# Other places for tanh and for the quantisation of h in a chain that runs inside an attention, and own banks, tiles and places for its last three batches

## The chip, the cores and the metric

The kernel runs on the 8 cores of one Trainium2 chip. Each core has its own 8 of the 64 batches and all weights, and the cores don't talk to each other. On a core, TensorE (PE in the profile) multiplies, VectorE (DVE), ScalarE (ACT) and GpSimd (POOL) do the rest, and SyncE (SP) issues the loads and stores. Each engine takes its instructions strictly in the order of the program; engines wait for each other by semaphores. Matmuls write to PSUM, 8 banks of 512 fp32 numbers on each of 128 partitions. The metric is the device time of the slowest core in microseconds (us).

## The reference

Eight layers follow each other on x (64 batches of 128 tokens of width 128): four pairs of a cross attention with 16 heads and a feed-forward layer. Only the last two layers matter here. The last attention (latents) takes the normalised context and the twice normalised x together as keys and values. The last layer works in blocks of 16 numbers that are rounded to a grid of four-bit floats and scaled back, for the weights and for both inputs:

```python
def fp4_quant_dequant(x):
    xb = x.reshape(shape[:-1] + (shape[-1] // BLOCK, BLOCK))
    scale = jnp.maximum(jnp.max(jnp.abs(xb), axis=-1, keepdims=True) / 6.0, jnp.float32(1e-12))
    xn = xb / scale
    idx = jnp.searchsorted(_MID, jnp.abs(xn))
    return (_GRID[idx] * jnp.sign(xn) * scale).reshape(shape)

def _L3_ffn_ref(x, w_gate, w_up, w_down):      # 352 inner columns
    gate = fp4_linear(x, w_gate)
    y = fp4_linear(x, w_up)
    h = jax.nn.silu(gate) * y
    return fp4_linear(h, w_down)

x = x + _L3_xattn_ref(ctx_1024, mask_BxS2_bf1, _layernorm(x, axis=-1), ...)
x = x + _L3_ffn_ref(_layernorm(x, axis=-1), ...)
```

## The kernel before

Everything stays in fp32. x lives in SBUF (`k.x`, in the profile `x_all`), one tile of 128x128 a batch. Each layer is a function (`attention`, `experts`, `quantised` and so on) that gives a step per engine; `build` writes the steps of all layers out one after the other.

The last attention has `G*NB+3 = 35` steps: batch b's four groups of heads are steps 4b to 4b+3. In one step TensorE multiplies queries and keys of this step into banks 0 and 1 (L266 for the mask, L272), transposes the probabilities of two steps ago (L294, banks 2 and 3) and multiplies them with the values (L321, L322, bank 4); projections for the next batch (L216 to L225) and the output projection (L234) go through banks 6 and 7. VectorE takes the row maximum (L628), turns it into a bias (`minus_peak`, L637), and later forms the reciprocal of the sums (L539) and scales the probabilities (L542). ScalarE does the four exponentials of a step (L463) and copies results out of PSUM (L434, L440, L450 and others). The output projection of batch b comes in step 4b+8, and x of that batch is then ready for the last layer (L507). In steps 32 to 34 no scores are left.

The last layer, `quantised`, has no phase of its own before x is there; it is a guest of the attention. Its chain for one batch has 37 links, and each batch's links count up one of two semaphores (`chain0`, `chain1`, by b % 2). The links are, in order: STATS, MOMENTS (VectorE), VARIANCE, ROOT (GpSimd), NORMED, ten quantising operations QX to QX+9, XT (transpose), XT_OUT (copy), GATE (matmul), TANH (ScalarE), SILU (VectorE), UP (matmul), H (VectorE), ten quantising operations QH to QH+9 of 352 columns, HT (three transposes), HT_OUT (two copies), Y (three matmuls), ADDED (VectorE). silu is formed with tanh, and every operation waits for all links before it (`after`). In the profile the operations of `Quantiser.step` have lines L1506 to L1526 with tile names `part_qx...` and `part_qh...`; the last gives `part_xq` or `part_hq`. XT is L1740, GATE and UP are L1742, HT is L1745, Y is L1748, TANH is L1758, SILU is L1710, H is L1712, ADDED is L1714.

Where a link stands is fixed by four tables (`VECTOR_AT`, `TENSOR_AT`, `SCALAR_AT`, `POOL_AT`): a pair (step from the batch's start, gap in that step). The attention calls the guest in the gaps of its own steps: VectorE has six a step, TensorE four, ScalarE three, GpSimd two. For ScalarE gap 0 is at the step's start, gap 1 behind the first evacuations, gap 2 just ahead of the four exponentials. For TensorE gap 0 lies between the two halves of the transposes, gap 2 ahead of scores and value products, gap 3 at the end. For VectorE gap 0 and 1 are around the scaling of the probabilities, gap 2 is ahead of the maximum, gap 3 behind it, gap 4 behind `minus_peak`, gap 5 at the end.

Batch b starts at step 4b+8, when its x is ready; the last one at step 35, one behind the attention's end. All batches but the last use bank 5 for every product (GATE, then UP, overwrite each other, so UP waits for SILU); the last uses bank 0. Tiles exist twice. QX+6 to QX+9 run on GpSimd for the first six batches, on VectorE for the last two. After the attention's 35 steps, eight steps of the chain alone follow.

## Time and profile before

| what | value |
|---|---|
| median of 3 runs | 811.03 us (809.21 to 812.82) |
| the profiled execution | 808.94 us |
| its span, slowest core | 807.4 us |
| spans of the eight cores | 802.2 to 807.4 us |
| TensorE busy | 714.0 us, 88% |
| VectorE busy | 484.6 us, 60% |
| ScalarE busy | 385.1 us, 48% |
| GpSimd busy | 129.5 us, 16% |
| mean granted clock of TensorE, slowest core | 0.959 |

The span is the time from the first to the last instruction of a core; the execution's own time has 1.5 us around it. The profile's page cuts the span in 40 slices of 20 us and gives each engine's busy share in tenths. The trace behind it gives for each instruction its start and length and what ended the idle time before it. The last attention begins near 541 us of the span, its first links of the guest near 600, and its last output projection ends near 768. [...]

### The profile page before, as it was taken

The page shows a single profiled execution, that of the slowest core. Times are in us where ns is not written, and L with a number is a line of the kernel's source. Part 1 is how long each engine was busy: PE and PEld are TensorE (multiplying, and loading weights), DVE is VectorE, ACT ScalarE, POOL GpSimd, SP SyncE. Part 2 cuts the span into 40 slices and gives each one's busy share as a digit, 9 for nine tenths or more (in the row PEclk, how much of TensorE's full clock was granted, in tenths as well). Part 3 has the DMA queues.
Part 4 walks back from the last instruction along what each step waited for, and adds up shares of the span by engine and source line. Part 5 has one row for each costly group of instructions (what it writes and reads, how often), then busy time and mean ns, then how long its engine had stood idle before and what let it go on. Part 6 is the DMA issues. An engine that isn't in the chain of part 4 may idle for free.

```text
span 807.4 us, 18389 instructions; the slowest of 8 cores (802.2 to 807.4 us)
## 1 busy us (share of the span) xinstructions
PE 714.0 (88%) x5769; PEld 601.3 (74%) x5769; DVE 484.6 (60%) x1385; ACT 385.1 (48%) x982; POOL 129.5 (16%) x214
## 2 busy tenths in 40 slices
PE   4998999889999899999999996988999898888733
PEld 2776999777887799998887874776777766766612
DVE  2897467798888476663434335743454665665552
ACT  2676333265656322224333423445877766666400
POOL 3210242200000122210000015620001111110100
PEclk9999799999999999999999998998999999999965
DMA  8920000000000110000000000000000000000000
GB/s 209 334 101 2 2 1 2 2 1 2 1 2 2 47 60 1 3 1 2 2 1 2 1 1 1 2 1 0 2 1 2 1 1 9 1 1 9 1 7 6
DMA packets 4373, 16.72 MB, mean 21 GB/s; under 512 B 684, under 2 KB 3309, under 8 KB 3514
## 3 DMA queue, kind: packets, MB, share of 16 engines
q1 hardware_dynamic: 4138, 15.48, 5.9%
q8 instruction: 51, 0.84, 0.4%
q14 instruction: 40, 0.33, 0.1%
q10 hardware_dynamic: 144, 0.08, 0.1%
HBM read 15.03 MB, written 0.52 MB: 19 GB/s over the span
## 4 chain that ended last, share of the span: by engine, by line
PE 68%; DVE 11%; issue 11%; ACT 5%; POOL 2%; DVEq 1%; DMA 0%; POOLq 0%; ACTq 0%
PE banks L1096 8%; PE banks L294 5%; PE banks L1108 4%; PE banks L234 4%; PE banks L773 4%; PE banks L816 3%; PE banks L216 3%; PE banks L272 3%; PE banks L223 3%; PE banks L220 2%; PE banks L317 2%; PE banks L1307 2%; PE banks L321 2%; PE banks L793 2%; PE banks L252 2%
## 5 line engine op out<-in xcount | busy, mean ns | idle before, releaser
L1096 PE MATMUL banks<-part_xn_t,w 128*128 128x128 f32 x768 | 103.9, 280 | 0.3 <-DVE part_h L1195 0.3
L1096 PEld LDWEIGHTS banks<-part_xn_t,w 128*128 128x128 f32 x768 | 95.5, 196 | 1.2 <-issue 1.2
L64 POOL TENSOR_SCALAR rstd<-moments 128x1 f32<-128x1 f32 x64 | 12.2, 190 | 470.6 <-DVE moments L58 470.3
L1108 PE MATMUL banks<-w,part_h 128*128 128x128 f32 x512 | 74.7, 279 | 0.1
L294 PE MATMUL banks<-constants,part_probs 128*77 128x128 f32 (+1 forms) x512 | 74.0, 281 | 0.2 <-issue 0.2
L294 PEld LDWEIGHTS banks<-constants,part_probs 128*77 128x77 f32 (+1 forms) x512 | 61.8, 151 | 9.6 <-issue 7.7
L628 DVE TENSOR_REDUCE part_peak<-banks 128x4 f32<-128x820 f32 (+1 forms) x48 | 44.9, 936 | 34.7 <-PE banks L272 28.7
L1108 PEld LDWEIGHTS banks<-w,part_h 128*128 128x128 f32 x512 | 64.8, 192 | 1.0 <-issue 0.2
L987 POOL TENSOR_TENSOR r_ex<-constants,r_shifted 128x8 f32<-128x8 f32 (+1 forms) x24 | 50.0, 2082 | 77.8 <-DVE r_shifted L983 77.8
L1208 DVE SCALAR_TENSOR_TENSOR x_all<-banks,part_gates,x_all 128x128 f32<-128x128 f32 x128 | 44.4, 346 | 21.9 <-PE banks L1108 16.8
L463 ACT ACTIVATE part_probs<-banks,part_minus_peak 128x205 f32<-128x205 f32 x128 | 53.3, 433 | 3.3 <-DVE part_minus_peak L637 3.2
L1159 ACT ACTIVATE part_silu<-banks 128x256 f32<-128x256 f32 x64 | 24.5, 383 | 52.4 <-PE banks L1096 46.0
L434 ACT ACTIVATE part_probs_t<-banks 77x512 f32<-77x512 f32 x64 | 37.9, 592 | 21.4 <-PE banks L294 21.2
L542 DVE TENSOR_TENSOR part_probs<-part_probs,part_recip 128x820 f32<-128x820 f32 (+1 forms) x48 | 45.0, 938 | 3.4
L440 ACT ACTIVATE part_probs_t<-banks 77x512 f32<-77x512 f32 (+1 forms) x64 | 38.0, 594 | 6.4 <-PE banks L294 6.4
L66 POOL TENSOR_TENSOR rstd<-rstd,constants 128x1 f32<-128x1 f32 x64 | 36.7, 573 | 10.1 <-POOL rstd L64 0.9
L816 PEld LDWEIGHTS banks<-v,part_probs_t 78*128 78x128 f32 x256 | 32.2, 192 | 7.4 <-issue 7.4
L450 ACT ACTIVATE w<-banks 128x256 f32<-128x256 f32 x32 | 12.3, 385 | 42.8 <-PE banks L322 42.8
L272 PE MATMUL banks<-part_k_t,part_q_t 64*128 64x205 f32 x256 | 32.5, 373 | 0.0
L816 PE MATMUL banks<-v,part_probs_t 78*128 78x65 f32 x256 | 32.2, 269 | 0.0
L216 PE MATMUL banks<-kv,w 128*128 128x205 f32 x128 | 30.0, 358 | 0.7 <-DVE x_all L1416 0.7
L1195 DVE TENSOR_TENSOR part_h<-banks,part_silu 128x256 f32<-128x256 f32 x64 | 26.9, 421 | 6.1 <-ACT part_silu L1159 5.2
(236 smaller groups left out, 1558.0 us busy)
## 6 DMA issues: line engine op xcount, KB each, us to landing
w<-in_w SPq DMA_DIRECT2D x1, 3076.0 KB, 24.1
w<-in_w SPq DMA_DIRECT2D x1, 2064.0 KB, 12.3
w<-in_w SPq DMA_DIRECT2D x1, 2060.0 KB, 14.7
w<-in_w SPq DMA_DIRECT2D x1, 2049.5 KB, 28.8
w<-in_w SPq DMA_DIRECT2D x1, 2049.0 KB, 9.2
w<-in_w SPq DMA_DIRECT2D x1, 1160.0 KB, 30.5
x_all<-in_x SPq DMA_DIRECT2D x4, 128.0 KB, 7.4
out_x<-x_all SPq DMA_DIRECT2D x4, 128.0 KB, 1.7
```

The lines of the kernel that those rows point to most:

```text
L216: last = nc.tensor.matmul(bank[:, j * NK:(j + 1) * NK], wk[:, ch * 128:(ch + 1) * 128], keys, start=True, stop=True)
L272: last = nc.tensor.matmul(score[:, r, c * NK:(c + 1) * NK], q_t[par][rows, ch * S:(ch + 1) * S], k_t[par][rows, ch * NK:(ch + 1) * NK], st ...
L294: last = nc.tensor.transpose(pt[part][0:height, j * 128:(j + 1) * 128], p[:, r, keys], k.ident)
L440: nc.scalar.activation(probs_t[0:height, 1, :], pt[1][0:height, :], ACT.Copy).then_inc(t1_free, 1)
L463: last = nc.scalar.activation(p[:, r, c * NK:(c + 1) * NK], score[:, r, c * NK:(c + 1) * NK], ACT.Exp, bias=minus_peak[:, h:h + 1], scale= ...
L542: nc.vector.tensor_tensor(p, p, recip[0][:, :].rearrange("p (r s) -> p r s", r=2).unsqueeze(3).to_broadcast([S, 2, SL, NK]), ALU.mult).the ...
L628: nc.vector.tensor_reduce(peak[:, :].rearrange("p (r s) -> p r s", r=2), heads_of(raw, NK), AX, ALU.max).then_inc(peak_done, 1)
L816: last = nc.tensor.matmul(pv[:, r, c * VD:(c + 1) * VD], probs_t[gg][:, r, c * S:(c + 1) * S], v[vp][:, gg * HG + 2 * c + r, :], start=Tru ...
L987: self.nc.gpsimd.tensor_tensor(self.ex, self.k.euler[:, 0:1].to_broadcast([128, self.e]), self.shifted, ALU.pow).then_inc(self.r.ex_ready, 1)
L1096: last = nc.tensor.matmul(up[n % UPS][:, j * 128:(j + 1) * 128], w_in[:, col:col + 128], xn_t[b % 2][:, :], start=True, stop=True)
L1108: last = nc.tensor.matmul(down[m % 2][:, i * 128:(i + 1) * 128], h[m % 4][:, (2 * i + c) * 128:(2 * i + c + 1) * 128], w_out[:, (u * PER + ...
L1208: nc.vector.scalar_tensor_tensor(out=row, in0=down[m % 2][:, i * 128:(i + 1) * 128], scalar=gates[bb % 2][:, e:e + 1], in1=row, op0=ALU.mu ...
```

## The change

It leaves all arithmetic as it is and moves links.

- For all batches: TANH goes from the start of step 5 to step 4, gap 2, ahead of that step's exponentials; H goes from (5, 3) to (5, 1), and QH to QH+9 each to an earlier gap, the last from (6, 5) to (6, 4).
- Tables per batch (`vector_at`, `tensor_at`, `scalar_at`, `pool_at`) replace the common ones, with entries of their own for the last three. Batch 5 (`NB - 3`) does its quantisation of h within step 5, with UP in front of the second half of the transposes. Batch 6 is one to two steps earlier; its QX+6 to QX+9 go to GpSimd. Batch 7 starts at 4b+8 = 36 as the others would, but its first links stand in step 34. After the attention four steps of the chain alone follow, not eight.
- Batch 7 has a third set of tiles and a third chain semaphore. Batches 6 and 7 use banks 0 and 2, and for UP banks 1 and 3 (`bank_up`). For these two, UP waits only for GATE, TANH for UP, SILU for TANH (`before_op`).

The diff, cut where code only takes the new helper's name:

```diff
@@ -1649,57 +1649,88 @@
-    ON_POOL_BEFORE = NB - 2
...
-                 QX + 6: (2, 2), QX + 7: (2, 3), QX + 8: (2, 4), QX + 9: (2, 5), SILU: (5, 0), H: (5, 3),
...
+                 SILU: (5, 0), H: (5, 1), QH: (5, 2), QH + 1: (5, 3), QH + 2: (5, 4), QH + 3: (5, 5), QH + 4: (5, 5), QH + 5: (6, 0),
...
-    SCALAR_AT = {XT_OUT: (4, 1), TANH: (5, 0), HT_OUT: (7, 1)}
+    SCALAR_AT = {XT_OUT: (4, 1), TANH: (4, 2), HT_OUT: (7, 1)}
...
+    vector_at, tensor_at, scalar_at, pool_at = ([dict(x) for _ in range(NB)] for x in (VECTOR_AT, TENSOR_AT, SCALAR_AT, POOL_AT))
...
+    tensor_at[NB - 3] |= {GATE: (4, 2), UP: (5, 0), HT: (6, 0), Y: (6, 3)}
...
+    tensor_at[NB - 1] |= {XT: (0, 0), GATE: (0, 1), UP: (0, 1), HT: (2, 0), Y: (2, 1)}
...
+    chain = [sem(f"chain{i}") for i in range(3)]
...
+    def own(b):
+
+        return 2 if b == NB - 1 else b % 2
 
     def start(b):
-        return 4 * b + 8 if b < NB - 1 else HOST_STEPS
+        return 4 * b + 8
...
+    def before_op(engine, b, op):
+
+        late = {UP: TANH, TANH: SILU, SILU: UP} if b >= NB - 2 else {}
+        after(engine, b, late.get(op, op))
...
     def bank(b):
-        return k.psum[:, 5 if b < NB - 1 else 0, :]
+        return k.psum[:, 5 if b < NB - 2 else 2 * (b - NB + 2), :]
+
+    def bank_up(b):
+        return bank(b) if b < NB - 2 else k.psum[:, 2 * (b - NB + 2) + 1, :]
...
+        elif op == UP:
+            if b >= NB - 2:
+                for signal, value in prev.released[2 * (b - NB + 2) + 1]:
+                    pe.wait_ge(signal, value)
+            last = nc.tensor.matmul(bank_up(b)[:, 0:F], xq_t[t][:, :], w_up, start=True, stop=True)
...
-    me.heads, me.steps = 0, start(NB - 1) + 8 - HOST_STEPS
+    me.heads, me.steps = 0, start(NB - 1) + 3 - HOST_STEPS
```

How instructions stand now, at two places with two engines each. In the steady part first ScalarE, from batch 2's step 4 to its step 5 (host steps 20 and 21): `part7_silu0` is written by TANH, the L463 row is the four exponentials. Before:

```order
L410 ACTIVATE part6_v1<-banks 77x512
L463 ACTIVATE part6_probs0,part6_total<-banks,part6_minus_peak 128x205 x4
L1758 ACTIVATE part7_silu0<-banks 128x352
L434 ACTIVATE part6_probs_t<-banks 77x512
L412 ACTIVATE w1<-banks 128x512
L440 ACTIVATE part6_probs_t<-banks 128x512
```

and with the change:

```order
L410 ACTIVATE part6_v1<-banks 77x512
L1794 ACTIVATE part7_silu0<-banks 128x352
L463 ACTIVATE part6_probs0,part6_total<-banks,part6_minus_peak 128x205 x4
L434 ACTIVATE part6_probs_t<-banks 77x512
L412 ACTIVATE w1<-banks 128x512
L440 ACTIVATE part6_probs_t<-banks 128x512
```

TANH and the four exponentials of the step have changed places; the copies behind them stand as they did.

Then VectorE, in batch 2's step 5 (and batch 3's step 1, as two chains run interleaved); `part7_silu0`, `part7_h0` and `part7_qh0` belong to batch 2, `part7_qx1` to batch 3. Before:

```order
L1506 TENSOR_REDUCE part7_qx1_peak<-part7_xn1 128x8
L539 RECIPROCAL part6_recip0<-part6_total 128x4
L542 TENSOR_TENSOR part6_probs0<-part6_probs0,part6_recip0 128x820
L1508 TENSOR_SCALAR part7_qx1_scale<-part7_qx1_peak 128x8
L1510 RECIPROCAL part7_qx1_inverse<-part7_qx1_scale 128x8
L628 TENSOR_REDUCE part6_peak<-banks 128x4
L1712 SCALAR_TENSOR_TENSOR part7_h0<-banks,part7_silu0 128x352
L1513 TENSOR_SCALAR part7_qx1_inverse<-part7_qx1_inverse 128x8
L637 TENSOR_SCALAR part6_minus_peak<-part6_peak 128x4
L1506 TENSOR_REDUCE part7_qh0_peak<-part7_h0 128x22
L72 TENSOR_SCALAR xn<-x_all,moments,rstd 128x128
L56 BN_STATS stats<-xn 128x6
```

and with the change:

```order
L1506 TENSOR_REDUCE part7_qx1_peak<-part7_xn1 128x8
L539 RECIPROCAL part6_recip0<-part6_total 128x4
L542 TENSOR_TENSOR part6_probs0<-part6_probs0,part6_recip0 128x820
L1743 SCALAR_TENSOR_TENSOR part7_h0<-banks,part7_silu0 128x352
L1508 TENSOR_SCALAR part7_qx1_scale<-part7_qx1_peak 128x8
L1506 TENSOR_REDUCE part7_qh0_peak<-part7_h0 128x22
L1510 RECIPROCAL part7_qx1_inverse<-part7_qx1_scale 128x8
L628 TENSOR_REDUCE part6_peak<-banks 128x4
L1508 TENSOR_SCALAR part7_qh0_scale<-part7_qh0_peak 128x22
L1513 TENSOR_SCALAR part7_qx1_inverse<-part7_qx1_inverse 128x8
L637 TENSOR_SCALAR part6_minus_peak<-part6_peak 128x4
L1510 RECIPROCAL part7_qh0_inverse<-part7_qh0_scale 128x22
```

H and the first operation of its quantisation (`qh0_peak`) now stand ahead of the maximum (L628), and the operations of the two batches alternate.

At the end, TensorE from the last value products to the end; hq1 is batch 5's, xq0 and hq0 are batch 6's, and batch 7's tiles have number 1 before and 2 after. Before:

```order
L234 MATMUL banks<-w2,w1 128x128 x8
L1745 MATMUL banks<-constants,part7_hq1 128x128 x2
L1745 MATMUL banks<-constants,part7_hq1 96x128
L1748 MATMUL banks<-w7,part7_hq_t1 128x128 x3
L1740 MATMUL banks<-constants,part7_xq0 128x128
L1742 MATMUL banks<-w7,part7_xq_t0 128x352 x2
L1740 MATMUL banks<-constants,part7_xq1 128x128
L1745 MATMUL banks<-constants,part7_hq0 128x128 x2
L1745 MATMUL banks<-constants,part7_hq0 96x128
L1742 MATMUL banks<-w7,part7_xq_t1 128x352
L1748 MATMUL banks<-w7,part7_hq_t0 128x128 x3
L1742 MATMUL banks<-w7,part7_xq_t1 128x352
```

and with the change:

```order
L234 MATMUL banks<-w2,w1 128x128 x8
L1781 MATMUL banks<-constants,part7_hq1 128x128 x2
L1781 MATMUL banks<-constants,part7_hq1 96x128
L1771 MATMUL banks<-constants,part7_xq0 128x128
L1773 MATMUL banks<-w7,part7_xq_t0 128x352
L1778 MATMUL banks<-w7,part7_xq_t0 128x352
L1784 MATMUL banks<-w7,part7_hq_t1 128x128 x3
L1771 MATMUL banks<-constants,part7_xq2 128x128
L1773 MATMUL banks<-w7,part7_xq_t2 128x352
L1778 MATMUL banks<-w7,part7_xq_t2 128x352
L1781 MATMUL banks<-constants,part7_hq0 128x128 x2
L1781 MATMUL banks<-constants,part7_hq0 96x128
```

The transpose, GATE and UP of batch 6 now stand ahead of Y of batch 5 (L1784, L1748 before), and XT, GATE and UP of batch 7 ahead of HT of batch 6.

Then VectorE at the same place, into the chains of batches 6 and 7; L507 is the attention's last add, L1714 (L1745 now) is ADDED. Before:

```order
L1524 TENSOR_TENSOR part7_qx0_ratio<-part7_qx0_ratio,part7_qx0_magic 128x128
L1526 TENSOR_TENSOR part7_hq1<-part7_qh1_ratio,part7_qh1_scale 128x352
L1526 TENSOR_TENSOR part7_xq0<-part7_qx0_ratio,part7_qx0_scale 128x128
L1714 TENSOR_TENSOR x_all<-x_all,banks 128x128
L1704 BN_STATS part7_stats1<-x_all 128x6
L1706 BN_AGGR part7_moments1<-part7_stats1 128x2
L1708 TENSOR_SCALAR part7_xn1<-x_all,part7_moments1,part7_rstd1 128x128
L1506 TENSOR_REDUCE part7_qx1_peak<-part7_xn1 128x8
L1508 TENSOR_SCALAR part7_qx1_scale<-part7_qx1_peak 128x8
L1510 RECIPROCAL part7_qx1_inverse<-part7_qx1_scale 128x8
```

and with the change:

```order
L507 TENSOR_TENSOR x_all<-x_all,banks 128x128
L1735 BN_STATS part7_stats2<-x_all 128x6
L1737 BN_AGGR part7_moments2<-part7_stats2 128x2
L1739 TENSOR_SCALAR part7_xn2<-x_all,part7_moments2,part7_rstd2 128x128
L1506 TENSOR_REDUCE part7_qx2_peak<-part7_xn2 128x8
L1508 TENSOR_SCALAR part7_qx2_scale<-part7_qx2_peak 128x8
L1510 RECIPROCAL part7_qx2_inverse<-part7_qx2_scale 128x8
L1513 TENSOR_SCALAR part7_qx2_inverse<-part7_qx2_inverse 128x8
L1515 TENSOR_TENSOR part7_qx2_ratio<-part7_xn2,part7_qx2_inverse 128x128
L1745 TENSOR_TENSOR x_all<-x_all,banks 128x128
L1518 TENSOR_SCALAR part7_qx2_magic<-part7_qx2_ratio 128x128
L1741 SCALAR_TENSOR_TENSOR part7_silu0<-part7_silu0,banks 128x352
```

Batch 7's first links stood behind batch 5's add (the first `x_all` row of before); now they stand behind the attention's last add and run on until batch 5's add, which is the L1745 row between `qx2_ratio` and `qx2_magic` of batch 7.

## Rows read from the trace of the kernel before

**Rows 1.** The page: its first line and the granted clock in 40 slices.
```profile
span 807.4 us, 18389 instructions; the slowest of 8 cores (802.2 to 807.4 us)
...
PEclk9999799999999999999999998998999999999965
```

**Rows 2.** Groups by line, TensorE, 540 to 769: count, busy us, mean ns, idle before.
```profile
L1742 PE MATMUL banks<-w,part_xq_t 128*128 128x352 f32 x24 | 9.6, 482 | 5.6 <-DVE part_silu L1710 5.6
...
L1745 PE MATMUL banks<-constants,part_hq 128*128 128x128 f32 (+1 forms) x15 | 2.6, 282 | 9.2 <-DVE part_hq L1526 9.2
```

**Rows 3.** Timeline, TensorE: start, length, engine, line, what, count, idle before and releaser.
```profile
683.85 0.83 PE L1742 MATMUL banks<-w,part_xq_t 128*128 128x352 f32 x2 [1.01 <-DVE part_silu L1710]
...
695.76 0.52 PE L1745 MATMUL banks<-constants,part_hq 128*128 128x128 f32 x3 [2.07 <-DVE part_hq L1526]
...
708.73 0.76 PE L1742 MATMUL banks<-w,part_xq_t 128*128 128x352 f32 x2
...
712.34 0.83 PE L1742 MATMUL banks<-w,part_xq_t 128*128 128x352 f32 x2 [1.01 <-DVE part_silu L1710]
713.01 0.30 PE L266 MATMUL banks<-mrow,ones 128*128 128x154 bf16 x2
...
714.13 0.45 PE L321 MATMUL banks<-part_probs_t,part_v 77*64 77x128 f32 x4
```

**Rows 4.** Timeline, ScalarE, 709 to 713.
```profile
709.48 0.42 ACT L463 ACTIVATE part_probs<-banks,part_minus_peak 128x205 f32<-128x205 f32 x1
...
711.11 0.46 ACT L1758 ACTIVATE part_silu<-banks 128x352 f32<-128x352 f32 x1
...
712.41 0.62 ACT L440 ACTIVATE part_probs_t<-banks 128x512 f32<-128x512 f32 x1
```

**Rows 5.** Timeline, VectorE, 683 to 696: reciprocal after b2's UP, last operation of hq.
```profile
684.27 0.17 DVE L539 RECIPROCAL part_recip<-part_total 128x4 f32<-128x4 f32 x1
...
695.08 0.54 DVE L1526 TENSOR_TENSOR part_hq<-part_qh_ratio,part_qh_scale 128x352 f32<-128x352 f32 x1
```

**Rows 6.** Timeline, VectorE: an independent neighbour, then a dependent one.
```profile
771.70 0.53 DVE L1526 TENSOR_TENSOR part_hq<-part_qh_ratio,part_qh_scale 128x352 f32<-128x352 f32 x1 [0.25 <-issue]
772.14 0.28 DVE L1526 TENSOR_TENSOR part_xq<-part_qx_ratio,part_qx_scale 128x128 f32<-128x128 f32 x1
...
794.59 0.52 DVE L1712 SCALAR_TENSOR_TENSOR part_h<-banks,part_silu 128x352 f32<-128x352 f32 x1 [1.77 <-PE banks L1742]
795.22 0.52 DVE L1506 TENSOR_REDUCE part_qh_peak<-part_h 128x22 f32<-128x352 f32 x1
```

**Rows 7.** Timelines of ScalarE, TensorE and VectorE, 761 to 769.
```profile
762.17 0.47 ACT L1758 ACTIVATE part_silu<-banks 128x352 f32<-128x352 f32 x1 [0.41 <-PE banks L1742]
...
763.41 0.83 PE L1742 MATMUL banks<-w,part_xq_t 128*128 128x352 f32 x2 [0.46 <-DVE part_silu L1710]
...
768.07 0.29 DVE L507 TENSOR_TENSOR x_all<-x_all,banks 128x128 f32<-128x128 f32 x1 [1.84 <-PE banks L234]
```

**Rows 8.** Timeline, GpSimd: first and last of four quantising operations of one batch.
```profile
747.78 0.65 POOL L1520 TENSOR_SCALAR part_qx_magic<-part_qx_magic 128x128 f32<-128x128 f32 x1 [9.76 <-DVE part_qx_magic L1518]
...
749.88 0.57 POOL L1526 TENSOR_TENSOR part_xq<-part_qx_ratio,part_qx_scale 128x128 f32<-128x128 f32 x1
```

**Rows 9.** Timelines of the last 32 us: TensorE, ScalarE, VectorE.
```profile
776.19 0.45 PE L1740 MATMUL banks<-constants,part_xq 128*128 128x128 f32 x1 [0.54 <-DVE x_all L1714]
777.16 1.51 PE L1742 MATMUL banks<-w,part_xq_t 128*128 128x352 f32 x2 [0.52 <-ACT part_xq_t L1756]
...
778.77 0.47 ACT L1758 ACTIVATE part_silu<-banks 128x352 f32<-128x352 f32 x1 [1.75 <-PE banks L1742]
...
790.51 1.48 PE L1748 MATMUL banks<-w,part_hq_t 128*128 128x128 f32 x6
...
800.26 0.87 PE L1745 MATMUL banks<-constants,part_hq 128*128 128x128 f32 x3 [5.78 <-DVE part_hq L1526]
...
803.64 0.29 DVE L1714 TENSOR_TENSOR x_all<-x_all,banks 128x128 f32<-128x128 f32 x1 [3.53 <-PE banks L1748]
```

More of the change, by code:

```diff
@@ L1689, in quantise @@
             after(engine, b, first)
-        last = quant[b % 2].step(engine, i, out[b % 2][:, :], src[b % 2][:, :], base(b) + first, on_pool)
+        last = quant[own(b)].step(engine, i, out[own(b)][:, :], src[own(b)][:, :], base(b) + first, on_pool)
         if i == LAST:
@@ L1717, in pool_op @@
     def pool_op(pool, b, op):
-        t = b % 2
+        t = own(b)
         if QX <= op <= QX + LAST:
@@ L1728, in tensor_op @@
     def tensor_op(pe, b, op):
-        t = b % 2
-        after(pe, b, op)
+        t = own(b)
+        before_op(pe, b, op)
         if op == XT:
@@ L1734, in tensor_op @@
                 pe.wait_ge(k.apart.copied, k.apart.COPIES[6])
-            elif b < NB - 1:
+            elif b < NB - 2:
                 after(pe, b - 1, LINKS)
             else:
-                for signal, value in prev.released[0]:
+                for signal, value in prev.released[2 * (b - NB + 2)]:
                     pe.wait_ge(signal, value)
             last = nc.tensor.transpose(bank(b)[:, 0:128], xq[t][:, :], k.ident)
-        elif op in (GATE, UP):
-            last = nc.tensor.matmul(bank(b)[:, 0:F], xq_t[t][:, :], w_gate if op == GATE else w_up, start=True, stop=True)
+        elif op == GATE:
+            last = nc.tensor.matmul(bank(b)[:, 0:F], xq_t[t][:, :], w_gate, start=True, stop=True)
+        elif op == UP:
[3 more added lines that the diff above has]
+            last = nc.tensor.matmul(bank_up(b)[:, 0:F], xq_t[t][:, :], w_up, start=True, stop=True)
         elif op == HT:
@@ L1752, in scalar_op @@
     def scalar_op(act, b, op):
-        t = b % 2
-        after(act, b, op)
+        t = own(b)
+        before_op(act, b, op)
         if op == XT_OUT:
@@ L1765, in vector_gap @@
         for b in range(NB):
-            for op, at in VECTOR_AT.items():
-                if at == (i - start(b), gap) and not (op in POOL_AT and b < ON_POOL_BEFORE):
+            for op, at in vector_at[b].items():
+                if at == (i - start(b), gap):
                     vector_op(dve, b, op)
@@ L1783, in pool_gap @@
         for b in range(NB):
-            for op, at in POOL_AT.items():
-                if at == (i - start(b), gap) and (op in (VARIANCE, ROOT) or b < ON_POOL_BEFORE):
+            for op, at in pool_at[b].items():
+                if at == (i - start(b), gap):
                     pool_op(pool, b, op)
```

47 lines of the change are left out of this document (30 added, 17 removed).

## The prediction, made before the changed kernel was run

> **What bounds the kernel now.** I read the page first, then the groups by line, then the timelines of single engines, then the order of the end. Batches are called b0 to b7, host steps are the 35 steps of the last attention, and "before" times are those of the trace. The span is 807.4 us; TensorE is granted its full clock (2.4 GHz) nearly everywhere and falls to half only in the last two slices of forty [rows 1]. In the last attention one batch takes 28.5 us, from one second gate/up matmul (UP) to the next (683.85 to 712.34 [rows 3]), and TensorE stands still only twice in it: 1.01 us before UP, which waits for silu, and 2.07 us before the transposes of hq (HT), which wait for the last quantising operation [rows 3]. Over the attention these two waits are 5.6 and 9.2 us [rows 2], five of the first at 1.0 and a shorter one, five of the second. So the steady part is bound by TensorE with two holes made by the chain. After x of b7 is there (768.07 [rows 7]), nothing hides the chains of b6 and b7: the last 39 us are one dependent walk over all engines at half clock, up to the last add at 803.64 [rows 9]. Both places are what the change touches.
>
> **Part 1, tanh ahead of the exponentials (b0 to b4, read at b3).** Before, tanh stood behind the four exponentials of its step at 711.11 [rows 4] and silu behind it, so UP began at 712.34 [rows 3]. Now tanh waits only for GATE, which ends at 708.73 + 0.76 = 709.49 [rows 3]; with 0.1 for the hop it begins at 709.6, silu at about 710.1, done by 710.7 with its hop. TensorE arrives at UP at 712.34 - 1.01 = 711.33, so that wait goes whole. What is queued behind the waiting tanh on ScalarE: the four exponentials. They began at 709.48 [rows 4] and now begin at 709.6 + 0.34 = 709.9, 0.45 later, and end at about 711.7. Who waits for them: the next scores, on TensorE at 713.01 - 1.01 = 712.0 [rows 3], so 0.2 us of cover is left there. The copies behind them come only about 0.1 later, as tanh and the exponentials only changed places: the second probability copy ended at 712.41 + 0.62 = 713.03 [rows 4], now 713.14, and with 0.14 for the hop holds the value products at 713.28, which TensorE could begin at 714.13 - 1.01 = 713.12 [rows 3]. So 0.16 of the 1.01 comes back. I take **0.85 us a batch**; ends: 0, if the exponentials or the copies are late by their whole cover, and 1.01.
>
> **Part 2, h and its quantisation one place earlier (read at b2).** VectorE does the same operations between the reciprocal at 684.27 and the end of hq at 695.08 + 0.54 = 695.62: 11.35 us with hardly a pause [rows 5]. The reciprocal itself is bound by the exponentials, 0.45 us after UP's start instead of 0.42, so nothing is won ahead of it. What changes is who stands beside whom: an operation that needs the one before it starts 0.1 after that one's end (0.52 long, next start after 0.63), an independent one starts 0.09 before the end (0.53 long, next start after 0.44) [rows 6]. The new order alternates the two chains better (no two of x's scale operations in a row; the last two of h have minus_peak between them). Adding every spacing of the new order by that rule gives 10.6 us, 0.76 less; some starts are late for no visible reason (0.25 in front of hq [rows 6]), and GpSimd's part runs beside it, so I take **0.55 us a batch** off the HT wait; ends 0 and 0.76. H now stands ahead of the peak and waits for UP: UP ends 0.8 after its start, VectorE comes to H 1.7 after it, so there is no new wait, and the peak waited for the scores anyway.
>
> For b0 to b3 that is 4 x (0.85 + 0.55) = 5.6 us. For b4 the last steps have no projections left, and the exponentials wait for minus_peak, behind h before. Without h (0.52 [rows 6]) in front of it minus_peak comes about half a microsecond earlier, and the scores of step 31 with it: 0.55. **Steady part: 6.2 us** (0 to 8).
>
> **Part 3, the end.** I walk it in before's clock and subtract the 6.2 at the end. b5: GATE moves ahead of the value products (which delays them by its 0.8 us), tanh stands behind the copy of their result. That copy ended at 762.17 - 0.41 = 761.76 [rows 7], now at 762.6, and tanh, which may start 0.1 before its neighbour's end, goes from 762.17 to 762.5. From tanh to UP took 763.41 - 762.17 = 1.24, so UP at 763.75, h at 764.7. UP now stands ahead of the second half of the transposes, of the value products and of the output projection of b7, whose add (768.07 before) becomes ready only near 769.8. But VectorE reaches it later still: between h and that add now stand b5's ten and b6's first six quantising operations, and the last of them starts at 764.7 + 5.7 = 770.4. (5.7 is what h to HT takes by itself, 800.26 - 794.59 [rows 6, 9]; b6's small operations fill its gaps.) GpSimd's four operations of b6: 0.4 to the first, then 749.88 + 0.57 - 747.78 = 2.67 [rows 8], so xq of b6 is transposed at 773.6. From transpose to GATE 777.16 - 776.19 = 0.97, GATE to its follower 1.61 and UP 1.5 (half clock) [rows 9]: 774.6, 776.2, done at 777.8. Y of b5 stands behind UP of b6 on TensorE and takes 1.48 [rows 9], so the add of b5 begins at 779.4.
> **A new wait**: that add now stands in b7's chain on VectorE, between its fifth and sixth quantising operation. b7's chain would be there at 770.6 + 3.8 = 774.4 and so waits about 5 us; its own late start costs nothing. Then five operations of b7 alternate with silu, h and three quantising ones of b6, by the spacing of rows 6 in 3.0 us to the transpose: 782.4. GATE 0.97 later, UP 1.7 later (it waits for GATE's end), tanh 1.61, h 1.2, HT 5.67, add 3.38 [rows 9]: 783.4, 785.1, 786.7, 787.9, 793.6, 797.0. To the span's end 807.4 - 803.64 = 3.76 [rows 1, 9]: 800.8, with 0.1 for b5's add within b7's chain 800.9. b6's own end (h at 780.2, hq done at 785.7, add near 790) lies beside it. **End: 6.5 us less.**
>
> **Sum.** 6.2 + 6.5 = 12.7. The profiled execution took 808.94 with a span of 807.4, 1.5 around it: 796.2. It lies 2.1 below the median of the three runs, 811.03, so I forecast 811.0 - 12.7 = **798.3 us**. The banks and tiles that b6 and b7 now have for themselves cost no instruction.
>
> **Rivals.** (A) The cover of the exponentials fails: tanh and exponentials on one in-order engine, scores only 0.2 behind. For: every term of part 1 sits within 0.2 of the next bound. Against: GATE ends 0.01 after the exponentials' old start. Then only about 1 us of the steady 6.2 is left: 803.5.
> (B) The end stays at full clock. Before, TensorE rests between short pieces there (5.78 us ahead of 800.26 [rows 9]) and has half clock: what takes 0.83 at 763.41 [rows 7] takes 1.51 at 777.16 [rows 9]. On the path lie GATE and UP of b6, Y of b5, and GATE, UP and Y of b7, six matmul groups at 0.7 each, HT with 0.35 and some 0.4 in small transposes, 5.0 in all: 793.3. For: fewer and shorter rests. Against: the wait of b7 leaves TensorE idle again between 779 and 782 and from 787 to 793.
> The Trainium skill's page "TensorE: Matmul & The Clock Gate" (What's actually happening) says that half clock is the resting state and that activity lifts it; by that rule the denser end would be this rival, and the trace agrees as far as the last slices being the idle ones.
> (C) b7's chain doesn't overlap b6's: if it went on only behind hq of b6 (785.7) it would end 5.3 later, 803.6. Against: the order of VectorE alternates them.
> (D) Slower: tanh holds the exponentials. It waits on ScalarE for GATE, and every exponential, copy and score behind it waits too. If GATE came w later than now, each of five batches would pay w - 1.2 against before; with the end's 6.5 it decides at w = 2.5, where the gain is gone (1.3 a batch is 6.5 over five), and w = 4 would give 811.0 + 5 x 2.8 - 6.5 = 818.5. The rows show w = 0.1.
> (E) The waits are not where the places say and nothing moves: 811.
>
> **How the numbers follow.** Forecast 0.64 (795.5 to 801.5: each term within its ends), A 0.12, B 0.11, C 0.05, D 0.03, E 0.05. The likeliest is 798.3. To leave out no more than two in ten the range takes in B's 793.3 and most of A and C: 793 to 804. A measurement here tells a difference above about 0.5%, 4 us; the forecast, A, B and C all lie beyond that: faster 0.92, same 0.05, slower 0.03.
>
> **What would show it.** In the profile after: UP of b0 to b3 without idle time before it, and silu without a wait for tanh; the HT wait of 2.07 down to about 1.5; one batch 27.1 us long instead of 28.5. At the end, an idle stretch of VectorE of about 5 us before b5's add, released by Y; HT of b7 about 14 after that add; last add near 791 from the span's start. Wrong would be: a new wait of the scores for the exponentials in every batch (A), a granted clock of 1.0 in the last slices (B), the long wait of VectorE elsewhere or missing.

## The result, and the profile after

The changed kernel takes **797.26 us** (median of five runs) against 810.61 us of the kernel before in the same series: 13.35 us less, ratio 0.9834 (95% interval 0.9818 to 0.9851). Forecast was 798.3, a gain of 12.7. Its profiled execution took 796.74 us. In some executions the cores of one die show a lower granted clock and the time is longer, up to 888 us; times of whole runs below are of the others, and where a profiled execution had such cores (end_only, two_chains, fill_end), single cores are picked from the rest.

The page of the kernel after, span and TensorE's clock, against [rows 1], and the spans of the cores:

```profile
span 795.2 us, 18390 instructions; the slowest of 8 cores (785.1 to 795.2 us)
...
PE 714.1 (90%) x5769; PEld 601.6 (76%) x5769; DVE 483.0 (61%) x1381; ACT 384.8 (48%) x982; POOL 132.9 (17%) x218
...
PEclk9999799999999999999999998999999999999885
```

```profile
core 0: 785.1 us, clock 0.973
core 1: 785.9 us, clock 0.969
...
core 3: 791.0 us, clock 0.970
core 4: 795.2 us, clock 0.962
```

The end is shorter and still not at full clock. New is the spread: 785 to 795 us over the cores, where it was 802 to 807. Part of it arises in the last attention, and the experiments explain that part: from its first scores to the last add the cores take 237.7 to 243.5 us, before 252.6 to 255.6. The cores also begin it at different times (542.4 to 549.7 us, before 543.0 to 548.2); why was not looked into.

Groups by line, TensorE, 540 to 765 of core 4, against [rows 2] (count, busy us, mean ns, idle before). A GATE or an UP is one matmul of the program and two records of the trace, so L1773 and L1778 have x12 for six batches:

```profile
L321 PE MATMUL banks<-part_probs_t,part_v 77*64 77x128 f32 x256 | 28.8, 293 | 3.5 <-ACT part_probs_t L440 3.4
L266 PE MATMUL banks<-mrow,ones 128*128 128x154 bf16 x64 | 9.8, 235 | 6.3 <-ACT part_probs L463 6.2
L1778 PE MATMUL banks<-w,part_xq_t 128*128 128x352 f32 x12 | 4.6, 466 | 1.0 <-DVE part_silu L1741 1.0
L1773 PE MATMUL banks<-w,part_xq_t 128*128 128x352 f32 x12 | 4.6, 465 | 1.0 <-ACT part_xq_t L1792 1.0
L1781 PE MATMUL banks<-constants,part_hq 128*128 128x128 f32 (+1 forms) x15 | 2.6, 282 | 5.8 <-DVE part_hq L1526 5.8
```

Two of these groups in the kernel before, core 7, 540 to 769:

```profile
L321 PE MATMUL banks<-part_probs_t,part_v 77*64 77x128 f32 x256 | 28.8, 294 | 1.7 <-ACT part_probs_t L440 1.7
L266 PE MATMUL banks<-mrow,ones 128*128 128x154 bf16 x64 | 9.8, 234 | 5.5 <-ACT part_probs L463 5.5
```

UP (L1778) waited 5.6 us for silu and now 1.0, all of it in b5. HT (L1781) waited 9.2 and now 5.8. Part comes back elsewhere: the value products (L321) wait 3.5 instead of 1.7 for the copies behind tanh (five new waits of 0.35, one in each of b0 to b4), the scores (L266) 6.3 instead of 5.5 for the exponentials, and GATE of b5, now early in its step, 1.0 for the copy of its x.

The end, TensorE of core 4, against [rows 7, 9] (start, length, line, idle before and releaser):

```profile
758.41 0.83 PE L1778 MATMUL banks<-w,part_xq_t 128*128 128x352 f32 x2 [1.01 <-DVE part_silu L1741]
...
768.10 0.30 PE L1771 MATMUL banks<-constants,part_xq 128*128 128x128 f32 x1 [2.27 <-POOL part_xq L1526]
768.92 1.51 PE L1773 MATMUL banks<-w,part_xq_t 128*128 128x352 f32 x2 [0.52 <-ACT part_xq_t L1792]
770.69 1.51 PE L1778 MATMUL banks<-w,part_xq_t 128*128 128x352 f32 x2 [0.26 <-PE banks L1773]
772.00 1.49 PE L1784 MATMUL banks<-w,part_hq_t 128*128 128x128 f32 x6
776.77 0.45 PE L1771 MATMUL banks<-constants,part_xq 128*128 128x128 f32 x1 [3.29 <-DVE part_xq L1526]
...
788.01 0.87 PE L1781 MATMUL banks<-constants,part_hq 128*128 128x128 f32 x3 [3.91 <-DVE part_hq L1526]
```

VectorE of the same core, the two waits and the last add:

```profile
769.30 0.34 DVE L1739 TENSOR_SCALAR part_xn<-x_all,part_moments,part_rstd 128x128 f32<-128x128 f32 x1 [3.11 <-POOL part_rstd L1756]
...
773.59 0.29 DVE L1745 TENSOR_TENSOR x_all<-x_all,banks 128x128 f32<-128x128 f32 x1 [2.30 <-PE banks L1784]
773.79 0.22 DVE L1518 TENSOR_SCALAR part_qx_magic<-part_qx_ratio 128x128 uint32<-128x128 uint32 x1
773.92 0.51 DVE L1741 SCALAR_TENSOR_TENSOR part_silu<-part_silu,banks 128x352 f32<-128x352 f32 x1
...
791.40 0.29 DVE L1745 TENSOR_TENSOR x_all<-x_all,banks 128x128 f32<-128x128 f32 x1 [3.54 <-PE banks L1784]
```

The forecast wait of about 5 us ahead of b5's add came as two: 3.11 us at b7's norm, whose root stood on GpSimd behind b6's four quantising operations, and 2.30 at the add.

**How the runs are compared.** Cores of one execution differ, since TensorE falls to half clock on some and not on others. So each core is measured from its first scores of the last attention (first L266) to its last add, and split at UP of b4 and of b5. Early in this attention some cores have 6.8 us at half clock (near 550 to 560) and others none; cores with this stretch are set beside cores with it. Behind UP of b4 no pair is alike, which matters below. Of the kernel before, core 7 is taken (first scores 548.23, UP of b4 740.16, UP of b5 763.41, last add 803.64), of the kernel after core 4:

| from first scores | UP of b4 | b4 to b5 | b5 to last add | all |
|---|---|---|---|---|
| before, core 7 | 191.94 | 23.24 | 40.2 | 255.4 |
| forecast, difference | -5.6 | -0.2 | -6.9 | -12.7 |
| after, core 4 | 184.66 | 25.71 | 33.0 | 243.4 |
| measured, difference | -7.28 | +2.47 | -7.2 | -12.0 |

The sum is within 0.7 us of the forecast, but its first two terms miss by 1.7 us one way and 2.7 the other; that they largely cancel is in part luck, as shown below.

### The profile page after: what moved, and what is told of

It reads as the page before. It is cut to its first block, busy times and chain, and to the rows that moved or that the text cites. A ratio compares the mean times of both kernels' runs of the same rounds, so it can differ in the third digit from the quotient of the medians.

```text
span 795.2 us, 18390 instructions; the slowest of 8 cores (785.1 to 795.2 us)
## 1 busy us (share of the span) xinstructions
PE 714.1 (90%) x5769; PEld 601.6 (76%) x5769; DVE 483.0 (61%) x1381; ACT 384.8 (48%) x982; POOL 132.9 (17%) x218
## 4 chain that ended last, share of the span: by engine, by line
PE 68%; issue 11%; DVE 11%; ACT 5%; POOL 3%; DVEq 1%; DMA 0%; ACTq 0%; POOLq 0%
PE banks L1096 8%; PE banks L294 5%; PE banks L1108 4%; PE banks L773 4%; PE banks L234 4%; PE banks L816 3%; PE banks L216 3%; PE banks L223 3%; PE banks L272 2%; PE banks L220 2%; PE banks L317 2%; PE banks L1307 2%; PE banks L793 2%; PE banks L757 2%; PE banks L252 2%
## 5 line engine op out<-in xcount | busy, mean ns | idle before, releaser
L628 DVE TENSOR_REDUCE part_peak<-banks 128x4 f32<-128x820 f32 (+1 forms) x48 | 44.8, 933 | 30.5 <-PE banks L272 26.1
L463 ACT ACTIVATE part_probs<-banks,part_minus_peak 128x205 f32<-128x205 f32 x128 | 53.3, 433 | 3.4 <-DVE part_minus_peak L637 3.4
L539 DVE RECIPROCAL part_recip<-part_total 128x8 f32<-128x8 f32 (+1 forms) x64 | 12.0, 187 | 33.2 <-ACT part_probs L463 31.1
L321 PE MATMUL banks<-part_probs_t,part_v 77*64 77x128 f32 x256 | 28.8, 293 | 3.5 <-ACT part_probs_t L440 3.4
L450 ACT ACTIVATE w<-banks 128x256 f32<-128x256 f32 x32 | 12.3, 383 | 38.6 <-PE banks L322 38.6
## 6 DMA issues: line engine op xcount, KB each, us to landing
w<-in_w SPq DMA_DIRECT2D x1, 1160.0 KB, 32.4
```

Of the source, the lines that this page charges most:

```text
L463: last = nc.scalar.activation(p[:, r, c * NK:(c + 1) * NK], score[:, r, c * NK:(c + 1) * NK], ACT.Exp, bias=minus_peak[:, h:h + 1], scale= ...
L628: nc.vector.tensor_reduce(peak[:, :].rearrange("p (r s) -> p r s", r=2), heads_of(raw, NK), AX, ALU.max).then_inc(peak_done, 1)
```

## The experiments

### Each part alone

**tanh_only**: the kernel before with tanh's new place for b0 to b4.

```diff
+    EARLY_TANH = {TANH: (4, 2)}
```

> The kernel before with one edit: TANH of batches 0 to 4 stands ahead of the exponentials (4, 2) and not behind them; everything else as before. My sum (UP no longer waits 1.01 us for silu, 0.16 of it comes back at the value products): 4 x 0.85 and about nothing for batch 4, 3.4 us faster, 0.42%. The waits of UP vanish, the waits of HT stay at 1.4 to 2.4 or grow a little, since TensorE is there 0.85 earlier and VectorE only bound by the exponentials. If that last is so, h and its quantisation don't come earlier by themselves, HT waits longer by what UP no longer waits and the gain is near 0. Rival A (the exponentials are held up and the scores wait): 0 to 1 us faster, with a new wait of L266 in every batch.

**h_only**: the kernel before with the new places of h and its quantisation for b0 to b4.

```diff
+    EARLY_H = {H: (5, 1), QH: (5, 2), ..., QH + 9: (6, 4)}
```

> The kernel before with the other half of the steady part: H and the ten quantising operations of batches 0 to 4 in their new places, TANH still behind the exponentials. My sum: 0.55 us a batch off the HT wait and 0.55 for batch 4, 2.8 us faster, 0.34%; the UP wait of 1.01 stays. H now waits for UP on VectorE, ahead of the maximum: UP is late here because silu is late, UP ends 0.8 after its start and VectorE comes to H after the scaling, 1.7 after UP's start, so no wait. Rival (no gain from other neighbours, only the number of operations counts): 0.

**steady_only**: both edits for b0 to b4, the old end.

> The kernel before with both edits of the steady part for batches 0 to 4, the last three batches and the end as before. My sum: 6.2 us faster, 0.76% (ratio 0.992), and the sum of tanh_only and h_only if the two are independent; the end from the last L507 add to the last add stays 35.5 us. Rival A: 1 us.

Measured from the first scores to UP of b4, which holds tanh's effect in five batches and h's in four, on cores with the same early stretch at half clock:

| | UP of b4 | against before |
|---|---|---|
| before (core 7) | 191.94 | |
| tanh alone (core 2) | 187.05 | -4.89 |
| h alone (core 5) | 189.68 | -2.26 |
| both (core 3) | 184.72 | -7.22 |
| changed kernel (core 4) | 184.66 | -7.28 |

The parts add up (7.15), and the end's edits do nothing ahead of UP of b4. **tanh**: no wait is left at UP in any of the five batches, the first batch wins 1.15 to 1.21, and from one UP to the next it is 27.2 us instead of 28.15 (0.89 to 0.96 a batch, forecast 0.85). The 0.85 was 1.01 less 0.16 that comes back at the value products; 0.35 comes back there, and HT's wait, which the sum left alone, falls by 0.17 (1.71 to 1.54). **h**: HT's waits go from 1.71, 1.72 and 2.07 to 1.12, 1.14 and 1.49, and from one UP to the next 0.47 to 0.59 a batch are won, 0.56 in the mean (forecast 0.55). UP of b4 itself, TensorE:

```profile
740.16 0.83 PE L1742 MATMUL banks<-w,part_xq_t 128*128 128x352 f32 x2 [1.12 <-DVE part_silu L1710]
```
```profile
732.34 0.76 PE L1745 MATMUL banks<-w,part_xq_t 128*128 128x352 f32 x2
```

The first is of the kernel before, the second of tanh_only: b4's wait, 1.12 us, was there and went too. As whole kernels, 804.1 (tanh, one run), 806.7 (h, the median of four) and 803.8 (both, the lower of two; the other took 812.2) stand beside 809.2 to 810.1 of before; one core decides these, so they are coarser than the stretches.

One stage on, at the scores of step 31, the two no longer stand as forecast: tanh alone has them 4.56 us sooner than before (forecast 3.4), h alone 1.84 (forecast 2.75), both together 6.50 (forecast 6.2). Of what h had won at UP of b4 half a microsecond is gone, and none was added for b4: the scores of step 30 wait longer for the exponentials (2.07 us in h_only, 1.62 before). And those of step 31 had no idle time before them in the kernel before, so minus_peak was not what held them.

**end_only**: the changed kernel with the old places for b0 to b4.

```diff
-SCALAR_AT = {XT_OUT: (4, 1), TANH: (4, 2), HT_OUT: (7, 1)}
+SCALAR_AT = {XT_OUT: (4, 1), TANH: (5, 0), HT_OUT: (7, 1)}
+scalar_at[NB - 3] |= {TANH: (4, 2), HT_OUT: (6, 1)}
```

(and h and its quantisation as before).

> The changed kernel with batches 0 to 4 in their old places (tanh behind the exponentials, h at (5, 3)), the last three batches as changed. My sum: 6.5 us faster than before, 0.8% (ratio 0.992), with the VectorE wait ahead of batch 5's add. Steady and end together give 12.7 to 13.4 if they are independent. Rival: the end needs the time that the steady part frees; then less than 4 us here and more than 6.5 between steady_only and the changed kernel.

From the first scores to the last add 245.2 us (core 0) against 252.6 of core 6 of the kernel before, a pair whose clock falls at the same place up to UP of b5 (near 691 only): **-7.4**. From UP of b4 to UP of b5 it is 22.04 instead of 21.69, 0.35 more (forecast 0.34 for the end's edits), and from there to the last add 32.4 instead of 40.2. So part 3 did what was walked, and 0.9 us more; 0.6 of that is clock: core 4 of the changed kernel needs 33.0 us here with TensorE at half clock from 10.2 us behind UP of b5 on, while this core changes between the two levels until 17.9 us behind it. Whole runs took 802.2 and 811.5.

### What the waits of the end are worth

**y_early**: Y of b5 ahead of b6's transpose on TensorE.

```diff
-tensor_at[NB - 3] |= {GATE: (4, 2), UP: (5, 0), HT: (6, 0), Y: (6, 3)}
+tensor_at[NB - 3] |= {GATE: (4, 2), UP: (5, 0), HT: (6, 0), Y: (6, 1)}
```

> The changed kernel with Y of b5 ahead of the transpose of b6's xq on TensorE instead of behind UP of b6. In the trace after, VectorE stands 2.30 us before b5's add for it. My theory: the stall goes, but silu of b6, which stands behind that add, then waits for its tanh (done at 772.76, silu began at 773.92), so only about 1.07 us come through to b7's chain: the stretch from the attention's last add (L507) to the last add of all goes from 26.2 to about 25.2 us. Rival: the whole stall was on the path, 23.9. Second rival: nothing, since GATE and UP of b6 now stand behind Y (1.49 us at half clock, from about 766.6) and lose what the stall gives back, 26.2.

Measured: 26.2 to 25.1 us, as the theory said. The add is no longer waited for, and silu behind it waits 1.24 us for tanh instead.

**x6_on_vector**: b6's last four operations on x on VectorE.

```diff
-pool_at[NB - 2] |= {QX + 6: (1, 1), QX + 7: (1, 1), QX + 8: (1, 1), QX + 9: (1, 1)}
+vector_at[NB - 2] |= {QX + 6: (2, 0), QX + 7: (2, 0), QX + 8: (2, 1), QX + 9: (2, 2)}
+pool_at[NB - 2] = {VARIANCE: (0, 1), ROOT: (0, 1)}
```

> The changed kernel with the last four quantising operations of b6's x on VectorE instead of GpSimd. In the trace after, they take 2.38 us on GpSimd (765.47 to 767.85) and the root of b7, which stands behind them there, holds b7's norm on VectorE for 3.11 us. My theory: on VectorE the four take about 1.3 us beside the last add's small operations, xq of b6 is transposed 0.9 us earlier, everything behind it too, and the 3.11 us wait goes; but it was covered by the wait for Y behind it, so the stretch from L507 to the last add loses 0.9 and no more: 26.2 to 25.3. Rival: the 3.11 us were on the path, 23.1. Rival on the other side: the four delay L507 itself and b7's norm, 26.5 or more.

Measured: 26.2 to 25.2 on core 5, and the norm's wait falls from 3.11 to 0.56. So at most 1.0 of the 2.6 us came through, and the wait was covered, as the theory said. The size agrees in part by luck: the transpose of b6's xq comes only 0.47 us earlier, and the rest of the 0.96 is clock, as more of b6's GATE and of b5's Y ran at full clock here than on core 4 of the changed kernel; cores 0 and 7, at half clock from 764 on, win 0.35 from UP of b5 to the last add. On cores whose output projection ran at half clock the gain is gone (238.2 to 238.5 over the whole stretch against 238.1): there VectorE waits for that projection, with the four operations queued behind. Core 2:

```profile
758.93 0.22 DVE L1518 TENSOR_SCALAR part_qx_magic<-part_qx_ratio 128x128 uint32<-128x128 uint32 x1
759.80 0.29 DVE L507 TENSOR_TENSOR x_all<-x_all,banks 128x128 f32<-128x128 f32 x1 [0.65 <-PE banks L234]
760.01 0.22 DVE L1520 TENSOR_SCALAR part_qx_magic<-part_qx_magic 128x128 f32<-128x128 f32 x1
```

**b7_ahead**: b7's quantisation of x ahead of b6's silu, b5's add behind.

```diff
-QX + 5: (-1, 0), QX + 6: (-1, 1), QX + 7: (-1, 2), QX + 8: (-1, 3), QX + 9: (-1, 4)
+QX + 5: (-1, 0), QX + 6: (-1, 0), QX + 7: (-1, 0), QX + 8: (-1, 0), QX + 9: (-1, 0)
-... QH + 9: (5, 5), ADDED: (7, 0)}
+... QH + 9: (5, 5), ADDED: (7, 4)}
```

> The changed kernel with two edits of VectorE's order: b5's add behind b6's fourth operation on h instead of inside b7's quantisation of x, and b7's last five quantising operations all ahead of silu of b6. TensorE's order stays. My theory: b7's xq is done by about 773.0 instead of 776.5, the transpose of it then waits for Y on TensorE (done 773.5), GATE of b7 comes 3.2 us earlier, and with the two chains of h beside one another the last add comes about 3 us earlier: from L507 to the last add 26.2 to 23.2. Rival: the two chains of h now meet on VectorE and cost one another what was won, so that under 1 us remains, 25.5 or more.

Measured: 26.2 to 23.6 (core 6, half clock at the same places as core 4 above), forecast 23.2. XT of b7 follows Y without a pause and its GATE comes 3.4 us earlier; 0.8 of that is lost again between UP and HT of b7 (9.25 us instead of 8.47), where the two chains of h stand side by side.

**two_chains**: x6_on_vector and b7_ahead together, Y of b5 behind UP of b7 and its add behind b6's chain, and the two chains of h one operation each in turn.

> The edits of the two kernels before it together, with Y of b5 behind UP of b7 on TensorE, its add behind the whole chain of b6, and the chains of h of b6 and b7 alternating on VectorE. Walked on the trace after: xq of b6 transposed at 767.3, UP of b6 at 769.8, b7's xq done at 770.8, its transpose behind UP of b6 at 771.4, GATE 772.4, UP 774.1, h of b7 777.0 to 777.2, its transposes 5.0 to 5.6 later at 782.5, last add 786 instead of 791.4: from L507 to the last add 26.2 to 21. Rival: VectorE becomes the bound between 772 and 783, since it has 24 operations of two chains there, about 10.5 us with their gaps, and GATE of b7 meets tanh and Y of b6: 22.5 to 24.

Measured: 22.1 to 22.2 on all eight cores, between forecast (21) and rival (22.5 to 24): b6's steps were 0.3 later than walked, b7's up to its h 0.6 to 0.8, and from its h to its HT it took 6.15 us instead of 5.0 to 5.6, since b6's operations stand between. One whole run took 792.1 us.

### What the clock is worth

**fill_end**: transposes of a constant, with no use for the result, in TensorE's rests of the end.

```diff
+def fill(n):
+    if n:
+        for signal, value in prev.released[7]:
+            nc.tensor.wait_ge(signal, value)
+    for _ in range(n):
+        nc.tensor.transpose(k.psum[:, 7, 0:128], k.ident, k.ident)
+FILL_OP = {(6, XT): 16, (6, GATE): 3, (7, XT): 26, (7, GATE): 3, (6, Y): 5, (7, HT): 30, (7, Y): 5}
```

> The changed kernel, with transposes of a constant into an unused bank in TensorE's rests of the end: 16 ahead of the transpose of b6's xq, 3 ahead of each GATE, 26 ahead of b7's transpose, 5 ahead of Y of b6 and b7, 30 ahead of HT of b7. They compute nothing that is used. Each takes about 0.12 us at full clock (16 matmuls of line 234 took 2.02), 0.23 at half, so at full clock they fit into the rests (2.27, 3.29, 3.91 us). This measures rival B of the prediction, whose price was 5.0 us. If activity lifts the clock and the price is right, the stretch from UP of b5 to the last add falls from 33.0 to about 28 us, and GATE takes 0.83 instead of 1.51. If the clock stays at half whatever TensorE does, the fillers overrun their rests: 34 to 37. If the clock rises but the walk is held by VectorE more than I counted, 29 to 31.

TensorE of core 0, which in every other stretch is like core 4 above (L1784 is GATE, L1789 UP, L1767 the fillers):

```profile
766.24 1.91 PE L1767 MATMUL banks<-constants 128*128 128x128 f32 x16
768.68 0.30 PE L1782 MATMUL banks<-constants,part_xq 128*128 128x128 f32 x1 [0.53 <-POOL part_xq L1526]
...
769.50 0.83 PE L1784 MATMUL banks<-w,part_xq_t 128*128 128x352 f32 x2 [0.17 <-ACT part_xq_t L1803]
770.58 0.83 PE L1789 MATMUL banks<-w,part_xq_t 128*128 128x352 f32 x2 [0.26 <-PE banks L1784]
...
785.11 0.52 PE L1792 MATMUL banks<-constants,part_hq 128*128 128x128 f32 x3 [0.80 <-DVE part_hq L1526]
```

GATE and UP take 0.83 us again, and from UP of b5 to the last add it is **28.45 us instead of 32.99**, on all eight cores. This is rival B's world, and its price was 4.5 (forecast 5.0). Whole runs took 792.7 and 792.9. The Trainium skill's page "TensorE: Matmul & The Clock Gate" (What's actually happening) says that half clock is the resting state and activity releases it; this pair of traces agrees. The fillers do useless work and pay for themselves because the engine rests there anyway.

**fill_all**: fillers in the rests of steps 30 to 34 too, `(4, HT): 11, (5, GATE): 7, (5, UP): 7, (5, HT): 6` and 12 ahead of the scores of step 30.

> The same, and fillers in the rests of the last attention's final steps as well: 12 ahead of the scores of step 30 (rest of 1.89 us), 11 ahead of HT of b4 (1.67), 7 ahead of GATE and UP of b5, 6 ahead of its HT. In the trace after, every core has a stretch at half clock there (6.8 us on cores 3 and 4, 3.4 on core 6), in front of UP of b5. If rests of under 2 us bring it about, it goes, and UP of b4 to UP of b5 falls from 25.7 us (22.8 to 23.8 on other cores) to about 22; the end as in the run before, so 8 us in all on cores like core 4. If the rests have nothing to do with it, 22.8 to 25.7 as before, or longer by overruns.

UP of b4 to UP of b5: 22.75 to 22.77 us on every core (about 22 expected), against 25.71. So 2.95 us of the 25.71 are the price of a stretch at half clock there. It depends on where the stretch lies: cores 0 to 2 of the changed kernel have it 7 us earlier and take 23.79, and core 6, with 3.4 us of it, takes 22.76, as HT of b4 waits 0.14 there in place of 1.67. The windows of TensorE in the changed kernel, core 4 (busy time by engine, and granted clock third from the end):

```profile
744.00:746.00 2.00, 1.53 (x12) 1.08 (x11) 0.92 (x2) 2.00 (x9) 0.00 (x0) 0.67 0.01 4
746.00:748.00 2.00, 2.00 (x18) 1.52 (x15) 1.05 (x2) 0.27 (x2) 0.00 (x0) 0.50 0.00 0
748.00:750.00 2.00, 2.00 (x14) 1.67 (x12) 0.41 (x2) 0.84 (x4) 0.00 (x0) 0.50 0.00 0
750.00:752.00 2.00, 2.00 (x14) 2.00 (x13) 0.29 (x1) 1.60 (x7) 0.00 (x0) 0.63 0.00 0
```

Seven of eight cores of the changed kernel have 6.8 us at half clock there, behind rests of 1.89 and 1.67 us (737 to 744); in the kernel before, five had 3.4 us near 750 and three none there. With fillers no core falls. The whole is 235.9 us from first scores to last add, 7.5 less than the changed kernel (8 expected); whole runs 789.8 and 790.6.

Fillers are not needed to read the price. Up to UP of b5 the program of y_early is that of the changed kernel, and its core 7 kept full clock there by itself; in the kernel before, core 1 did. UP of b4 and of b5, y_early, core 7:

```profile
732.61 0.76 PE L1778 MATMUL banks<-w,part_xq_t 128*128 128x352 f32 x2
...
755.37 0.83 PE L1778 MATMUL banks<-w,part_xq_t 128*128 128x352 f32 x2 [1.01 <-DVE part_silu L1741]
```

and the kernel before, core 1:

```profile
738.74 0.83 PE L1742 MATMUL banks<-w,part_xq_t 128*128 128x352 f32 x2 [1.12 <-DVE part_silu L1710]
...
760.43 0.83 PE L1742 MATMUL banks<-w,part_xq_t 128*128 128x352 f32 x2 [0.46 <-DVE part_silu L1710]
```

At full clock it is 22.76 with the change and 21.69 before, so only 1.4 of the 2.47 us by which this stretch grew on core 4 are clock (2.95 now, 1.55 before); the other 1.07 are there at full clock too.

**two_full**: two_chains with fillers.

> The kernel with both chains side by side (from UP of b5 to the last add 28.9 us), with fillers as in the run before, fitted to its rests: 13 ahead of b6's transpose, 10 ahead of b7's, 22 ahead of HT of b6, 8 ahead of HT of b7. At full clock GATE and UP of both, and Y, HT of b7 lie on the path: four times 0.7, 0.7 and 0.35, minus what VectorE takes for both chains, so 25 to 26. If the clock stays at half: 30 or more. The whole would be about 3.5 us below the run with both chains and some 8 us below the changed kernel, if full clock holds from step 30 on.

From UP of b5 to the last add 26.8 us (25 to 26 expected), whole runs 787.7 and 787.9: 28.9 less 2.1, where 2.9 to 3.9 were expected. VectorE, with two chains of h, is the bound there now: HT of b6 and b7 still wait 0.86 and 1.10 us for it.

**two_full_start**: and 17 fillers in the rest of 2.61 us ahead of the second scores of the attention.

```diff
+        if layer == 3 and i == 1:
+            take(pe, 4)
+            for _ in range(17):
+                nc.tensor.transpose(pv[:, 0:128], k.ident, k.ident)
```

> The kernel with both chains and fillers, and 17 fillers more in the rest of 2.61 us that TensorE has ahead of the second scores of the last attention, into the bank of the value products, which nothing uses yet. In the run before it three cores of eight (1, 3 and 7) had 6.8 us at half clock from 548 to 556, behind that rest, and took 234.4 us from the first scores to the last add where the other five took 231.5. If the rest brings the fall about, no core falls there and all take 231.5 (a core that has its fall ahead of the first scores as well); the slowest core gains up to 2.9 us. If the fall comes at its own times whatever TensorE does at 547, some cores keep it and 234.4. If the fillers delay the scores (17 at 0.12 us are 2.0 of the 2.61 us), all cores take more than 231.5.

```profile
core 0: 778.4 us, clock 0.995
...
core 6: 785.2 us, clock 0.982
core 7: 778.7 us, clock 0.995
```

All eight cores take 231.5 us from first scores to last add, and none falls at 548 to 556; the fillers cost the scores nothing. The slowest core, 6, has its half-clock stretch at 538 to 545, ahead of this attention. Whole runs took 785.6, 786.8 and 788.0 us: ratio to before 0.971 (0.9686 to 0.9734). It leaves no work out and is faster than both kernels.

From the first scores to the last add, cores with a stretch at half clock early in the attention, and without:

| | with | without |
|---|---|---|
| before | 255.3 to 255.6 | 252.6, 253.9 |
| after | 243.4 to 243.5 | 237.7 to 238.1 |
| two_chains | 239.3, 239.4 | 235.3 to 235.4 |
| fill_end | 238.9 to 239.1 | 234.2 |
| fill_all | 235.9 | 233.1 |
| two_full | 234.3 to 234.5 | 231.4 to 231.6 |
| two_full_start | none | 231.5 |

## Why the prediction came out, point by point

- **Part 1**, 0.85 a batch for b0 to b3: 0.89 to 0.96 measured, 1.2 in the first. The chain of reasons held (UP of b0 to b3 without idle time; tanh ends before TensorE is there). Inside the 0.85 two sizes were off and cancel: 0.35 comes back at the value products, not 0.16, and HT's wait falls by 0.17. "Silu without a wait for tanh" failed: it still waits 4.7 us over five batches (12.3 before), at no cost, as TensorE is not there yet. The number of batches was mis-sized as well. The sum gave b4 only h's half microsecond, though its UP waited as the others' did, and tanh moves there too: 4.9 us instead of 3.4 at UP of b4, 4.6 at the scores of step 31.
- **Part 2**, 0.55 a batch: 0.56 alone. The spacing of dependent and independent neighbours on VectorE gave 0.76; the stretch from the reciprocal to the end of hq went from 11.35 to 10.75 us, 0.6 less. The 0.55 itself was a judgement between 0 and 0.76, and that it fits to 0.01 is luck.
- **b4, 0.55 sooner**: failed. It rested on scores that wait for minus_peak behind h, and those of step 31 waited for nothing. h alone brought them 1.84 us sooner, not 2.75. The total at these scores still fits, 6.56 us sooner with the change against 6.2 forecast, because what tanh brings in b4 was left out and what h brings was put too high: luck.
- **23.0 us from UP of b4 to UP of b5**: failed. It took 25.71, 2.7 too much, of which 1.4 are clock and 1.3 are not. The clock: "full clock nearly everywhere" was read from slices of 20 us, and before's 3.4 us at half clock (price 1.55) were carried over unchanged, where 6.8 us came (price 2.95). The rest: at full clock the forecast comes to 21.69 - 0.21 = 21.48, and it takes 22.76. This part belongs to the split more than to the walk, since b4's UP came earlier than forecast and that gain is partly handed back ahead of the scores of step 31. From those scores to UP of b5 it is 10.10 us before (core 1) and 10.43 with the change (y_early, core 7), both at full clock: 0.33 more, forecast 0.34.
- **Part 3**: from UP of b5 to the last add 33.0, walked 33.35. The last add is at 791.40, forecast 790.8. One step failed without cost: I had b7's norm come by itself and did not look at who is queued ahead of its root on GpSimd. It waited 3.11 us, hidden because the chain would have waited for Y anyway; x6_on_vector showed that, as 2.6 us less of this wait brought 0.96 us at most. The wait for Y inside b7's chain was forecast and found; it is worth 1.1 us by itself (y_early) and 2.6 where b7's operations move with it (b7_ahead).
- **Rivals**. A: UP does not wait, and the scores' wait for exponentials grew by 0.8 us in all, not by 1 a batch. B: the end stayed at half clock (GATE 1.51), so it was rightly not the forecast; 4.5 us was its price. C: b7's chain overlaps b6's. D and E: not seen.
- **The signs**: b2 to b3 took 26.95 us (27.1 forecast, 28.49 before); HT wait at b2 1.31 (about 1.5); last add at 791.40 (near 791 forecast).

## What to carry to other kernels

A tuned kernel's short rests on TensorE can cost more than they last: when the clock falls with them, the next matmuls pay as well. Look at the granted clock of every core in windows of 1 or 2 us, not in the page's slices, and price a rest with and without it. In a drain of dependent chains, place a covered step's result (here b5's add) behind the chain that ends last. For a table of places, count for each batch which terms apply to it, the last one too. And check a sum at more than one place: two terms here missed by 1.2 and 0.9 us in opposite directions, and only the parts run alone showed it.
